# The four channel blocks of the state-space stage: a loop on each engine, or the blocks written out

### Which function is being tuned?

```
xn = gamma * (x / (rms + EPS));  xp = xn @ W_in.T + b_in          # 192 -> E = 384 channels
xc = causal convolution of xp with 4 taps, per channel
step: h = sigmoid(A) * h + sigmoid(Bp) * xt ;  y = sum_n h * sigmoid(C)   # 16 states, 325 steps
out = y @ W_out.T + b_out + residual
```

### What was edited?

On all five engines the hardware loop over the blocks becomes a Python loop, which writes the blocks out one after the other. k is then a number, and every threshold, address and slice that depends on it is a constant in its instruction. The order of the units, the tiles, the semaphores and what is computed stay as they are.

```
@@ block.sync
-            with sp.Fori(0, NBLK - 1) as k:
+            for k in range(NBLK - 1):
                 body(k, False)
             body(NBLK - 1, True)
@@ block.gpsimd
-            with pool.Fori(0, NBLK) as k:
+            for k in range(NBLK):
                 for g in range(NG):
@@ block.scalar
-            with act.Fori(0, NBLK - 1) as k:
+            for k in range(NBLK - 1):
                 body(k, False)
             body(NBLK - 1, True)
@@ block.vector
-            with dve.Fori(0, NBLK - 1) as k:
+            for k in range(NBLK - 1):
                 body(k, False)
             body(NBLK - 1, True)
@@ block.tensor
-            with pe.Fori(0, NBLK - 1) as k:
+            for k in range(NBLK - 1):
                 body(k, False)
             body(NBLK - 1, True)
```

### Where does the old version spend its time?

One profiled execution on the slowest core, in us unless ns is written; L12 is line 12 of the kernel. 1 busy time (PEld: TensorE's weight loads), 2 busy tenths in 40 slices (PEclk: granted clock), 3 DMA queues, 4 the chain that ended last, 5 costly groups with the idle time before them and its releaser, 6 DMA issues. The chain is left out here.

```text
span 1382.1 us, 38297 instructions
## 1 busy us (share of the span) xinstructions
PE 1162.4 (84%) x11847; PEld 1097.3 (79%) x11847; DVE 807.8 (58%) x2553; ACT 689.2 (50%) x1544; POOL 388.4 (28%) x358
## 2 busy tenths in 40 slices
PE   0398993565589999999999589995699999999998
PEld 0398893343479898898898389985699999999998
DVE  0778978873832633633536457777456556565664
ACT  2265662253752332232233246654577777777775
POOL 6877000002000300201202105546123333333332
PEclk9999997685789998998999889997899999999999
DMA  8866412005310322333233489992111111111110
GB/s 187 186 99 146 108 36 65 28 1 180 156 27 21 86 80 76 71 93 79 61 100 93 136 253 304 307 282 98 51 41 46 46 41 45 43 46 46 43 46 22
DMA packets 166427, 133.83 MB, mean 97 GB/s; under 512 B 77989, under 2 KB 155932, under 8 KB 164704
## 3 DMA queue, kind: packets, MB, share of 16 engines
q1 hardware_dynamic: 152352, 112.22, 30.2%
q0 software_dynamic: 10384, 17.49, 4.0%
q10 hardware_dynamic: 3600, 3.01, 0.8%
HBM read 89.97 MB, written 43.53 MB: 97 GB/s over the span
## 5 line engine op out<-in xcount | busy, mean ns | idle before, releaser
L2132 POOL DMA_INDIRECT out_dram<-ob,oi x89 | 127.0, 1427 | 283.4 <-DVE ob L2186 277.9
L2242 PE MATMUL ph<-zt,wc 64*128 64x128 f32 x3204 | 197.1, 274 | 3.0 <-issue 1.5
L2242 PEld LDWEIGHTS ph<-zt,wc 64*128 64x128 f32 x3204 | 191.7, 189 | 5.9 <-ACT zt L2144 2.9
L2234 PE MATMUL py<-w2c,ht 64*128 64x192 f32 x2136 | 194.1, 327 | 1.4 <-DVE yb L2184 1.4
L1499 PE MATMUL pa<-wi,xn 96*85 (+3 forms) x2048 | 186.9, 247 | 3.1 <-POOL mc L1351 2.9
L1499 PEld LDWEIGHTS pa<-wi,xn 96*85 96x85 f32 (+1 forms) x2048 | 181.4, 155 | 4.4 <-POOL mc L1351 3.1
L2157 ACT ACTIVATE ht<-ph,bc 128x128 f32<-128x128 f32 x534 | 156.5, 371 | 47.3 <-PE ph L2242 47.3
L2234 PEld LDWEIGHTS py<-w2c,ht 64*128 64x128 f32 x2136 | 172.7, 187 | 1.8 <-issue 1.3
L1362 POOL TENSOR_TENSOR bd<-rr,mc 128x656 f32<-128x656 f32 x48 | 61.5, 1282 | 309.0 <-PE pb L1517 188.0
L1373 DVE COPY x<-pa 85x384 f32<-85x384 f32 x100 | 55.4, 554 | 147.2 <-PE pa L1499 147.2
L341 PE MATMUL ps_y<-wg,xt 128*112 128x192 f32 x672 | 122.1, 333 | 13.4 <-DVE yg L431 13.4
(11 more groups left out here) (318 smaller groups left out, 1962.9 us busy)
## 6 DMA issues: line engine op xcount, KB each, us to landing
y<-yd SPq DMA_DIRECT2D x41, 384.0 KB, 4.8
gp<-kd SPq DMA_DIRECT2D x48, 246.0 KB, 2.8
xg<-in_x SPq DMA_DIRECT2D x16, 588.0 KB
xr<-xs SPq DMA_DIRECT2D x89, 98.0 KB, 1.9
yd<-yt SPq DMA_DIRECT2D x56, 144.0 KB, 1.9
hb<-h SPq DMA_DIRECT2D x41, 192.0 KB, 5.7
yd<-yt SPq DMA_DIRECT2D x40, 192.0 KB, 2.1
xg<-in_x SPq DMA_DIRECT2D x48, 112.0 KB
```

What stands on the lines that cost most here:

```text
L2132: pool.indirect_dma_start(out, bass.IndirectOffsetOnAxis(ap=oi[j][:, 0:1], axis=0), ob[j][:], None, bounds_check=bound, oob_is_err=False). ...
L2234: m = pe.matmul(py[h][:], ht[j][r, k, :], w2c[j % 2][r, k, :], start=(k == 0), stop=(k == FC - 1))
L2242: return pe.matmul(ph[c % 4][:, c // 4, :], wc[j][r, f:f + 128], zt[j][r, part, :], start=start, stop=stop, skip_group_check=True)
```

### How long did it take before?

| | |
|---|---|
| median of 3 runs | 1388.22 us (1386.19 to 1389.48) |
| the profiled execution | 1383.82 us, its span 1382.1 us |
| `mix` | from about 395 us of the span to 790 us |
| `project_route` | from 790 us to about 972 us |
| `experts` | from there to the end |
| busy over the span | PE 84%, PE weight load 79%, DVE 58%, ACT 50%, POOL 28% |
| mean granted clock of TensorE | 0.928 of full speed |

### What did the forecast say?

PE was taken to bound `mix`, with branch stalls lowering its clock. Gains of 3.49 + 13.04 + 0.2 = 16.7 us, rounded to 16.5, off the median 1388.2 gave 1371.7 us, range 1366 to 1379.

### Did it help?

Faster: a run takes 1.2% less time than it did.

The changed kernel takes 1371.13 us, the median of 4 runs (1370.97 to 1374.06), against 1388.85 before (1386.19 to 1390.75). The medians lie 17.7 us apart. The ratio is 0.9879, with a 95% interval of 0.9859 to 0.9899: 1.2% faster. Predicted were 1371.7 us and a range of 1366 to 1379.

What follows compares the result with a forecast made beforehand.

Steps and rivals of the forecast that it cites:

- The branches: PE ahead of the I parts of blocks 1 and 2: idle time from two taken branches goes, 3.49 us gained.
- The clock: I parts of blocks 1 and 2: without the idle time PE's clock no longer falls, 13.04 us gained.
- The register instructions: Block 0's I part: register instructions go on every engine, 0.2 us gained, bounds 0 and 0.45; X/T parts nothing.
- The branches of the others: Branches of ACT, DVE, POOL and SP in `mix`: nothing gained; DVE 0.8 us late were PE's loop alone written out.
- The added code: PE's longer stream, four blocks for two: costs nothing, at most 8.2 us at one place.
- Rival C: PE's loop in `experts`: moved code makes its 20 branches slow, up to 3.36 us each, 1439 us; chance 0.03.
- Rival A: Starts of I parts: gap shrinks but clock still falls, at both 1384.7 us, at one 1378.2; chance 0.08.
- Rival B: Starts of blocks: stall isn't the branch's, or new code stalls in its place; time stays at 1388; chance 0.04.
- D: Between 786 us and `experts`: a phase shift changes clock falls, 3 us either way, 1368.7 to 1374.7; inside the forecast's 0.80.

Runs made afterwards that it cites:

- the first experiments: Kernel before with only PE's block loop written out: 1371.99 us, ratio 0.9860; with all engines' but PE's written out: 1388.04 us, ratio 0.9973.
- the last experiment: Changed kernel with the experts' tile loop also written out on all engines: 1371.34 us, ratio 0.9885; changed kernel beside it: 1369.23 us, ratio 0.9872.

### Why was the prediction right, step by step?

1. **The branches.** I took 1.73 + 1.76 us from PE's idle time. It went from 2.54 and 2.57 to 0.80 twice: 1.74 + 1.77. The run with PE's loop alone written out shows whose branch it was. Right.

2. **The clock.** I took 6.44 + 6.60 us, on the evidence that blocks 0 and 3 kept their clock over gaps of 1.05 and 0.81 us. Measured were 40.96 - 34.67 = 6.29 and 41.12 - 34.53 = 6.59. Right, and the runs with idle time and with filler show the cause, which at that point was only inferred. What I didn't know is how narrow the margin is. The 0.80 us that is left keeps the clock, and 1.6 us loses it in most executions.

3. **The register instructions.** 0.2 us taken, bounds 0 and 0.45. Block 0's I part gave 34.97 - 34.53 = 0.44, the upper end. The X/T parts gave some more, which I had put at nothing. From the last state transpose to the next I part the three blocks took 57.61, 57.49 and 55.89 us, now 55.57 each; less the branches' 3.51 that is 0.77. Of it 0.58 is the start of the X units behind the transpose, 0.38, 0.23 and 0.39 us before and 0.14 each time now. So this term was mis-sized: 1.2 us for 0.2. It makes the difference between 16.5 and the measured 17.5 in `mix`. Whose instructions they are can be told from the two halves of the change. With PE's loop alone written out, block 0's I part takes 34.82 us and the three stretches 55.63 us each; with the four others alone block 0's takes 34.67. So some 0.6 of the 0.77 us are PE's own, and of the 0.44 about 0.15 are PE's and 0.3 the others'.

4. **The branches of the others.** I had DVE 0.8 us late were PE's loop alone written out. The copy of its first I unit came 2.7 us behind PE's start, for 2.2 in the changed kernel, so it was 0.5 us late; the two I parts were 0.1 and 0.6 us longer. Right in kind.

5. **The added code.** Nothing, as taken. There is no new stop in PE's stream. Rival C has fallen: branches at L2108 of 0.208 us. The Trainium skill gives TensorE a capacity of 2048 instructions ("Runtime: NRT & Kernel Launch", Instruction fetch mechanics). The trace doesn't bear out that a pass within it is kept: one of 1799 wasn't, one of 1671 was. Whether less can be held, or code fetched ahead of the branch takes a part of the room, no run shows.

Rival A didn't happen, but was closer than its chance of 0.08 says: with 0.8 us more of idle time the clock fell in nearly every execution. Rival B has fallen with the first experiments. Of D something is there: behind `mix` the profiled execution took 3.3 us more than before. It is 1.6 us up to PE's first matmul of `experts` (at 961.1 us, before at 975.4) and 1.7 from there on, each within the 2 us that I had allowed. I had put the phase at 3 us either way; that it was the clock's phase isn't shown.

The distances between the I parts, 90.10, 90.24 and 90.10 us, lie at or just under the 90.2 to 90.6 that I had given, by the mis-sized term of step 3.

My sum against the profiled execution, 1367.3, was 3.9 us off: `mix` gained 1.0 us more, but it started 1.6 us later and what follows took 3.3 us more. The sum against the median was 0.6 off. The second is partly luck. It started from 1388.2, the median of three runs, where all four give 1388.85. The median of the changed kernel was 1369.2 in the last experiment, and that of the kernel before moved between 1385.5 and 1390.8.

### What carries over to other kernels?

Look at the branch rows of each loop's own line. In this kernel most take 0.05 or 0.2 us and aren't worth a thought; the one of 3.5 us was that of a pass too long for its code to be kept, and such idle time on TensorE may cost several times its length in clock. On DVE look behind the branch instead: its row took 63 ns, and the next instruction came 3.1 us later. Price a stop on TensorE by what the clock does behind it: here 2.5 us of idle time cost 2.5 and then 6.3 to 6.6 more. If such a stop can't be removed, useless matmuls over it may pay: six of them gave back 5.2 us in `mix`, four were too few in the profiled execution.

### What did the runs show that I hadn't expected?

- Idle time of 1.6 us on a TensorE that was otherwise busy lowered the clock in eight of nine executions, by their mean clock; a single stop of 0.80 to 1.05 us ahead of an I part didn't in any profile. The cost was 4.9 us in each place of the profiled one.
- The limit of a kept pass lies between 1671 and 1799 instructions of TensorE. The kernel before was 128 or fewer above it.
- An increment of a semaphore on TensorE costs 153 ns when many stand in a row ((6.93 - 0.81) / 40), though its own row shows 51 ns.
- DVE's pass of 352 instructions goes on 3.1 us behind its branch, ACT's of 242 after 0.2 us. That the limit of a kept pass lies between the two for these engines is a guess; no run varied them.
- Behind a late branch the code can be late a second time: 0.91 and 0.52 us after 17 records of the I part. The kernel before, where TensorE is slow by then, doesn't show it.
